# Bias products one place earlier in an image's opening, loads in pairs ahead of the stores, and new placement tables

## The edit

The small bias products now stand in front of the sixth of eight product groups that open an image (index 5 of `BEGIN`), where they stood in front of the seventh. The loads go two, none, none, two ahead of four stores, not one, one, none, two. The statistics matmuls of group B stand two product groups later, those of A one later and those of D one earlier. The order of the A and C units is changed in three places. The tables are new: VectorE still does nine evictions in a period, the second one (e = 1) among them.

```diff
-UNITS = (B_ORDER[0:8] + A_ORDER[0:4] + C_ORDER[0:5] + A_ORDER[4:5] + C_ORDER[5:6] + A_ORDER[5:6] + C_ORDER[6:8] +
-    A_ORDER[6:8] + D_ORDER[0:8])
+UNITS = (B_ORDER[0:8] + A_ORDER[0:4] + C_ORDER[0:4] + A_ORDER[4:5] + C_ORDER[4:7] + A_ORDER[5:7] + C_ORDER[7:8] +
+    A_ORDER[7:8] + D_ORDER[0:8])
...
-STATS_AT = {(4, 2): 0, (12, 1): 2, (22, 1): 3, (27, 3): 4, (30, 1): 1}
+STATS_AT = {(4, 3): 0, (12, 1): 2, (22, 0): 3, (27, 3): 4, (30, 3): 1}
...
-OUT_DVE = {4: [4], 6: [5], 8: [8], 13: [13], 14: [14], 16: [16], 18: [18], 19: [19], 30: [30]}
-OUT_ACT = {1: [0, 1], 2: [2], 3: [3], 7: [6], 8: [7], 10: [9, 10], 11: [11, 12], 16: [15], 18: [17], 21: [20],
-    22: [21, 22], 24: [23], 25: [24], 26: [25], 27: [26], 28: [27, 28], 30: [29]}
-
-SQ_AT = {2: [0], 4: [1, 2, 3, 4], 7: [5, 6], 8: [7], 10: [8, 9], 13: [10, 11, 12], 16: [13, 14], 19: [15, 16],
-    20: [17, 18, 19], 22: [20, 21], 25: [22, 23], 28: [24], 30: [25, 26, 27, 28, 29, 30], 31: [31]}
-
-HAAR_OWN = {0: [4], 7: [5], 8: [6], 11: [7]}
+BIAS_AT = 5
+
+OUT_DVE = {1: [1], 6: [5], 8: [8], 12: [13], 16: [16], 18: [18], 19: [19], 26: [25], 30: [30]}
+OUT_ACT = {1: [0], 2: [2], 3: [3], 4: [4], 7: [6], 8: [7], 10: [9, 10], 11: [11, 12], 14: [14], 15: [15], 18: [17],
+    21: [20], 22: [21, 22], 25: [23, 24], 27: [26], 28: [27, 28], 30: [29]}
+
+SQ_AT = {2: [0, 1], 4: [2, 3, 4], 6: [5], 7: [6], 10: [7, 8], 11: [9], 13: [10, 11], 14: [12], 16: [13, 14],
+    19: [15, 16, 17], 20: [18, 19], 22: [20, 21], 27: [22, 23], 28: [24, 25, 26], 30: [27, 28, 29, 30], 31: [31]}
+
+HAAR_OWN = {0: [4], 6: [5], 8: [6], 13: [7]}
...
-BN_A = {0: [4], 2: [5, 6], 3: [7]}
-BN_C = {6: [0, 1, 2], 10: [3, 4, 5, 6, 7]}
-BN_D = {15: [0, 1, 2], 17: [3, 4], 20: [5, 6, 7]}
-BN_A_NEXT = {22: [0, 1], 29: [2], 31: [3]}
-BN_B_NEXT = {25: [0, 1], 27: [2, 3], 28: [4, 5], 29: [6, 7]}
-
-LOADS_AT = (1, 1, 0, 2)
+BN_A = {2: [4, 5, 6, 7]}
+BN_C = {4: [0], 6: [1, 2], 9: [3], 10: [4, 5, 6, 7]}
+BN_D = {11: [0], 14: [1, 2], 17: [3, 4], 18: [5, 6], 20: [7]}
+BN_A_NEXT = {22: [0, 1], 28: [2], 31: [3]}
+BN_B_NEXT = {25: [0], 27: [1, 2, 3], 28: [4, 5], 29: [6, 7]}
+
+LOADS_AT = (2, 0, 0, 2)
...
-                        if (e, g) == (0, GROUPS - 1):
+                        if k == BIAS_AT:
                             bias_sums(n)
                         products(n, wrap, e, g)
```

## The computation

```python
x = x + silu(batchnorm(haar_conv(groupnorm(x))))   # Haar + 3x3 depthwise conv on channels 0-63, the other 192 pass through
W = softplus(P) * mask + 1e-3 * eye                # 256 x 256
x = x + einsum('oi,bihw->bohw', W, groupnorm(x))   # x: (16, 256, 128, 128) f32
```

## Where the time went without the edit

| what | value |
|---|---|
| device time, median of 3 runs | 2254.2 us (2252.33 to 2261.15) |
| the profiled execution | 2255.33 us, its span 2253.3 us |
| TensorE busy (matmul) | 1919.5 us, 85% |
| VectorE busy | 1902.2 us, 84% |
| ScalarE busy | 1706.6 us, 76% |
| GpSimd busy | 1382.7 us, 61% |
| DMA over the span | 240 GB/s |
| granted TensorE clock, mean | 0.968 |

### Profiler output for the unedited kernel

The page is one execution under the profiler, slowest core; times in us unless marked ns, Lnnn a source line. Parts: engine busy times, 40 slices in busy tenths (PEclk is TensorE's granted clock), DMA queues, the critical chain, the costliest instruction groups (busy, mean ns, idle before and its releaser), DMA issues.

```text
span 2253.3 us, 29014 instructions
## 1 busy us (share of the span) xinstructions
PE 1919.5 (85%) x8640; PEld 848.9 (38%) x8640; DVE 1902.2 (84%) x4363; ACT 1706.6 (76%) x2398; POOL 1382.7 (61%) x1574
## 2 busy tenths in 40 slices
PE   0019989898998989899898989989898998989899
PEld 0004433343443434344343434434343443434344
DVE  8888998899899888989889898998889898899500
ACT  2757877688788877878787887888788787878833
POOL 6857666585765658476565847667584765758000
PEclk9999999999999999999999999999999999999999
DMA  8306867677686767678676777767676775767334
GB/s 314 149 0 240 292 223 257 221 279 267 247 288 226 277 216 268 244 262 285 218 275 230 278 253 250 281 226 276 227 272 250 265 281 214 280 235 282 131 146 152
DMA packets 214109, 539.67 MB, mean 240 GB/s; under 512 B 16448, under 2 KB 17344, under 8 KB 213952
## 3 DMA queue, kind: packets, MB, share of 16 engines
q1 hardware_dynamic: 213952, 537.84, 66.6%
HBM read 269.34 MB, written 268.44 MB: 239 GB/s over the span
## 4 chain that ended last, share of the span: by engine, by line
PE 27%; DVE 26%; ACT 17%; DMA 15%; issue 10%; POOLq 2%; DVEq 1%; POOL 1%; SPq 1%; ACTq 0%
PE mm L321 26%; DVE bnst L600 9%; DMA xs<-in_x 8%; ACT junk L375 8%; DVE xs L668 7%; DMA out_x<-stage 7%; ACT stage L367 4%; ACT silu L405 4%; DVE stage L676 3%; DVE cpad L611 2%; POOLq L474 1%; DVE st L640 1%; DVE st L639 1%; DVEq L638 1%; DVE sm L554 1%
## 5 line engine op out<-in xcount | busy, mean ns | idle before, releaser
L321 PE MATMUL mm<-xs,lhs 64*128 64x512 f32 x8192 | 1875.1, 611 | 56.6 <-ACT stage L367 24.1
L321 PEld LDWEIGHTS mm<-xs,lhs 64*128 64x128 f32 x8192 | 800.2, 192 | 1046.7 <-issue 869.6
L668 DVE SCALAR_TENSOR_TENSOR xs<-xs,silu 128x1024 f32<-128x1024 f32 x512 | 616.1, 1214 | 82.1 <-ACT silu L405 74.2
L478 POOL TENSOR_TENSOR u<-u,lv 128x512 f32<-128x512 f32 x512 | 651.7, 1273 | 42.6
L600 DVE BATCH_NORM_STATS2 bnst<-xs 128x6 f32<-128x512 f32 x1024 | 633.8, 680 | 38.2 <-DMA xs<-in_x 36.9
L367 ACT ACTIVATE stage<-mm,bias 128x1024 f32<-128x1024 f32 x377 | 414.7, 1106 | 280.8 <-PE mm L321 231.2
L375 ACT ACTIVATE junk<-xs 128x1024 bf16<-128x1024 f32 x512 | 538.5, 1052 | 83.9 <-DVE xs L668 58.6
L405 ACT ACTIVATE silu<-xs,pas_b,pas_s 128x1024 f32<-128x1024 f32 x384 | 456.4, 1200 | 97.4 <-DVE bias L733 42.6
L475 POOL TENSOR_SCALAR lv<-cpad,cn 128x512 f32<-128x512 f32 x512 | 356.6, 697 | 88.8 <-issue 88.8
L509 POOL TENSOR_SCALAR lv<-xs,cn 128x512 f32<-128x512 f32 x128 | 90.0, 703 | 393.8 <-DMA xs<-in_x 247.7
L402 ACT ACTIVATE silu<-u,acts 128x256 f32<-128x256 f32 x512 | 258.9, 555 | 5.6 <-POOL u L485 3.1
(11 more groups left out here) (67 smaller groups left out, 371.7 us busy)
## 6 DMA issues: line engine op xcount, KB each, us to landing
xs<-in_x SPq DMA_DIRECT2D x512, 512.0 KB, 5.4
out_x<-stage SPq DMA_DIRECT2D x512, 512.0 KB, 3.5
stage<-in_P_t SPq DMA_DIRECT2D x1, 256.0 KB, 12.8
stage<-in_mask_t SPq DMA_DIRECT2D x1, 256.0 KB, 13.1
stage<-in_eye_t SPq DMA_DIRECT2D x1, 256.0 KB, 14.0
cn<-in_params SPq DMA_DIRECT2D x1, 111.0 KB, 2.1
```

What stands on the lines that cost most here:

```text
L321: last = pe.matmul(mm[m][:, bank * HALF:(bank + 1) * HALF], lhs[lanes, g, out_columns(g, m)], xs[lanes, slot(g, q, wrap), h * HALF:(h + 1) ...
L478: last = pool.tensor_tensor(acc, acc, prod, ALU.add)
L668: dve.scalar_tensor_tensor(out=x1, in0=x1, scalar=1.0, in1=silu[:, (i % 2) * CHUNK:(i % 2 + 1) * CHUNK], op0=ALU.mult, op1=ALU.add, accum_ ...
```

## Timing with the edit

The edit saved 1.2% of the run time.

The changed kernel takes 2230.66 us (median of 5 runs, 2227.09 to 2238.14) against 2255.94 us for the kernel before on the same chip. The ratio is 0.9877, with a 95% interval of 0.9852 to 0.9902: faster by 1.2%, or about 25 us. The span of the profiled execution went from 2253.3 to 2230.1 us.

What follows compares the result with a forecast made beforehand. No engine alone was the bound: TensorE and VectorE, both near 85% busy, meet at TensorE's fixed places. Three terms summed to 2.3 us by 15 periods, or 34 us, of which 26 us was taken: 2228 us, range 2200 to 2258 us.

Steps and rivals of the forecast that it cites:

- an earlier bias: Opening of a period: bias products one place earlier bring the bias about 0.9 us forward, part capped; 0.7 us counted.
- B's statistics later: End of a period: statistics two groups later make eviction 30's tile ready before VectorE, idle 0.83 us, needs it; 0.8 us.
- earlier loads: VectorE's statistics wait for loads 36.9 us in all; last of four loads goes out one store earlier; 0.8 us a period.
- a discount of 8 us: Over the 15 periods: shuffled units can open new waits elsewhere, so 26 us of the 34 us was taken.
- nothing for the 2.02 us wait for C's statistics: TensorE's wait ahead of C's statistics within a period: no gain counted from the change.
- part of this comes back as later stores: Loads term: part of the gain from earlier loads returns as later stores, leaving 0.8 us counted.
- the strongest way to the other side: Paired loads hold stores back and new A/C order makes ScalarE or VectorE wait about 2 us a period net; 2285 us.
- The probability of 0.7 for a gain: Whole kernel: chance 0.7 of faster by over 0.5%, against 0.14 within 0.5% and 0.16 slower by over 0.5%.

## Review

### Why the prediction was right in its number and wrong in its steps

The prediction was 2228 us, with 2200 to 2258 us as the range, and 2230.66 us was measured. The gain was forecast as three terms: an earlier bias (0.7 us a period), B's statistics later (0.8 us) and earlier loads (0.8 us), less a discount of 8 us for new waits of the reshuffled units. The gain of the bias place held, that of the loads has the wrong sign, that of B's statistics is nothing, and the main cause was not among them.

**The main cause: the new tables, evictions and squares above all.** The prediction gave the tables no gain and took 8 us off for them. With the new tables, order of units and places of the statistics matmuls in the kernel before, and the bias and the loads as they were, the time was 2210.71 us, a ratio of 0.9799, about 45 us less. With the old evictions and squares put back into that kernel the ratio was 1.0107; putting VectorE's statistics and Haar places back left 0.9857, and the old order of units 0.9766. The new evictions with the old squares and all else old were 2.1% slower than the kernel before, so it is the set that gains and not who empties which tile. What the new places of A's and D's statistics matmuls add to it was not measured.

The step that failed was "nothing for the 2.02 us wait for C's statistics", for which the prediction gave no reason. On the mean of twelve periods that wait was 1.80 us in the kernel before and 0.63 us with the new tables alone. It is TensorE's share of what VectorE lost on its way from the bias products to these statistics: VectorE was idle there 5.2 us a period before (1.95 for the bias products, 1.33 for ScalarE's SiLUs, 1.60 for loads, 0.27 for a tile) and 3.5 us with the new tables (1.25, none, 0.77 and 1.43 us). And the wait costs more than itself. In the kernel before, eight of the eleven waits of about 2 us or more ahead of C's statistics were followed by 3.4 us at 1.2 GHz, and none of the four below 1 us was. In the period whose wait is 2.02 us, TensorE did ten records of products from 1141 to 1144 us at a granted clock of 0.50, and sixteen in the next 3 us at 0.98. With the new tables alone only one wait of fifteen, of 2.36 us, was followed so. Between C's and D's statistics the lower level took 1.7 us a period before and none with the new tables, an estimate of 0.8 us lost. With the 1.2 us of wait that is 2.0 of the 3.0 us by which the mean period got shorter (131.63 to 128.64 us); another 1.1 us is the opening (6.36 to 5.23 us), of which more under TensorE's clock. These are readings of the traces; no run took this wait away by itself.

ScalarE's longest waits, up to 6.6 us before, are no cause of it. In the kernel before:

```profile
1143.17 1.11 ACT L367 ACTIVATE stage<-mm,bias 128x1024 f32<-128x1024 f32 x1 [5.91 <-PE mm L321]
```

This is tile 12, inside which C's statistics matmul stands; that ran at 1139.69 us, and the two groups behind it mostly at the lower clock. So ScalarE's 5.91 us, from 1137.26 us, is in the main TensorE's wait seen from the next engine.

**The loads: the wrong sign.** The step was that the last of four loads goes out one store earlier, so that the statistics wait less, for 0.8 us a period. With the loads put back in the changed kernel it took 2200.95 us, 30 us less, and the mean period was 127.98 us and not 130.56 us. So pairs cost 2.6 us a period where a gain of 0.8 us was counted; with the bias products as before they cost 1.0% as well (0.9902 against 0.9799). The step itself was seen in one place: up to C's statistics VectorE waited 0.16 us a period for loads with pairs and 0.69 us without. But between C's and D's statistics it waited 0.67 against 0.23 us, so that over the span its wait for loads did not change to speak of (36.9 us before, 31.9 us after, 29.4 us with the loads put back), and ScalarE's wait for stores did (45.7, 134.0 and 23.1 us). What the prediction set too low was "part of this comes back as later stores": more than all of it came back. The opposite case was named as the strongest way to the other side, but priced together with the order of the units, and that turned out neutral.

**The bias place: the right mechanism, and the right size as long as the loads are not paired.** Moved alone it gave a ratio of 0.9946, about 12 us, where 0.7 us by 15 or about 10 us was counted. TensorE's idle 1.00 us for the first eviction is 0.35 us, close to the 0.7 us of the step. With the new tables and the old loads it took the ratio from 0.9799 to 0.9743, about the same gain, though these intervals overlap. In the changed kernel, with the bias products put back, the time was 2236.51 us: about 6 us, inside the intervals, and the mean period did not grow (130.36 against 130.56 us). That the pairs of loads hold ScalarE's evictions up, so that an earlier start of the image is waited away later, would explain the smaller gain, but the difference is within the noise.

**B's statistics: the mechanism seen, the gain nil.** The wait ahead of them fell from 4.64 us to 2.83 us in the periods shown, and VectorE no longer waits for the tile of eviction 30. But this put no work into the wait; it moved two product groups from behind it to in front of it. What had covered ScalarE's emptying of tile 29 was gone, and TensorE now waits 2.94 us for it in every period. With the matmul back in its old place the changed kernel took 2230.83 us, no different. The prediction looked only at the wait ahead of the moved instruction. Whether the same holds with the loads as before was not run.

**The sum.** Taken from the ratios: tables 2.0% down, the bias place 0.6% down, loads 1.3% up, which makes 1.2%. The forecast of 26 us met the measured 25 us by luck. A gain of 45 us was left out and 8 us taken off in its place; against that, a cost of 30 us was counted as a gain of 12 us, and 12 us were counted for B's statistics, which gave nothing. The probability of 0.7 for a gain was borne out, but not by the reasons given.

**TensorE's clock.** It was left out of the prediction altogether. Counted from the granted clock in stretches of 1 us, it was at 1.2 GHz for 143 us of the kernel before and for 89 us of the changed one. Before, each long idle time ahead of B's statistics is followed by about 3.4 or 6.8 us at that level, in eight of twelve periods part of the next image's opening runs at it as well, and so does the work behind most of the 2 us waits for C's statistics. After, it is 6.8 us right behind the wait in nearly all periods, the openings are at full speed, and no wait for C's statistics is above 0.44 us. This is seen in the opening up to the bias products: 6.36 us on the mean before, and 5.22 or 5.23 us in every kernel with the new places of the statistics matmuls and the old bias place. It hangs on B's place: with B's matmul put back in the changed kernel nine of twelve openings had the lower level again (5.64 against 4.37 us). The Trainium skill, "TensorE: Matmul & The Clock Gate", section "Terms", puts the penalty of throttled time at the share of the clock that is withheld, here one half. By that, 54 us less of it is an estimate of 27 us, and this case's trace agrees roughly: TensorE's busy time fell by 22.8 us, from 1919.5 to 1896.7 us, and its waits did not fall (326.8 us before and 327.9 us after). But less time at the lower clock is no proof of a shorter kernel: with B's statistics put back there were 113 us of it and the same time at the end.

### What to carry to other kernels

Where engines have a fixed program order, a long wait is seldom cured where it is recorded: ScalarE's longest wait here was TensorE's wait for VectorE at one remove. Follow such a chain to the engine that lost time first, and ask what it waited for before. Ask also whether the wait is followed by a lower clock, for then it costs more than its own length. Tables that share an engine move together: new evictions with the old squares and statistics cost 2.1%, and all the new tables together took off 2.0%. A load pulled ahead in a queue that it shares with stores can be paid by the next store, so look at who waits for the stores first. And a forecast should be tested term by term even where its total is met.

### What the runs showed of the hardware

A wait can make the work behind it dearer. Stretches of after around its waits at a period's end (us, busy by engine, then the granted clock, the share of the DMA engines and GB/s):

```profile
1194.00:1197.00 3.00, 0.38 (x2) 0.30 (x2) 2.76 (x13) 1.75 (x3) 0.00 (x0) 0.84 0.00 0
1197.00:1203.00 6.00, 5.55 (x14) 2.48 (x16) 5.38 (x14) 3.85 (x5) 0.00 (x0) 0.51 0.47 175
1203.00:1206.00 3.00, 1.67 (x9) 0.64 (x7) 2.00 (x7) 2.07 (x4) 0.00 (x0) 1.00 0.35 112
```

The clock fell while TensorE stood in two waits of 2.83 and 2.94 us with one small matmul between them, and 16 records of products then took 6.38 us, where 16 at the full clock take 3.70 us. So 5.8 us of waiting cost another 2.7 us at the point where the end of the image depends on it. In the kernel before, a single wait of 4.64 us did the same, and so did eight of the eleven waits of about 2 us or more ahead of C's statistics (one of 2.86 us did not); none of those below 1 us did.
